# Second attention's output stored from another queue, and values kept in rows of 4 KB per partition

## What was changed

The second attention's store of `o_sb` is issued by ScalarE, on its own DMA queue, instead of by GpSimd. The first store of a round is issued at the end of ScalarE's step 42, behind that step's exponential; the second is issued at the end of the round. VectorE waits on the store's own semaphore, and GpSimd no longer waits for or frees anything about `o_sb`. The values of both attentions lie in DRAM as (group, partition, tile, column) instead of (group, token, column): a load of `v` reads 4 KB that are contiguous per partition, where it read eight rows of 512 bytes, and a projection writes its rows of 512 bytes 4 KB apart.

```diff
--- before.py
+++ after.py
@@ -287,9 +287,8 @@
                         sp.wait_ge(bank_free, b * GT + (NBANK + g + 1))
                         sp.sem_inc(passed)
                         if name == "v":
-                            rows = slice(s * CH + j * P, s * CH + (j + 1) * P)
                             for a in range(2):
-                                sp.dma_start(v_d[bass.ds(b * NG + 2 * a, 2), rows, :].rearrange("g p c -> p g c"),
+                                sp.dma_start(v_d[bass.ds(b * NG + 2 * a, 2), :, s * (CH // P) + j, :].rearrange("g p c -> p g c"),
                                              st_v[i][:, 2 * a * P:2 * (a + 1) * P].rearrange("p (g c) -> p g c", g=2))\
                                     .then_inc(stored[i], 16)
                         else:
@@ -528,7 +527,7 @@
                         pool.dma_start(q4[s][g * DH:(g + 1) * DH, :, :].bitcast(F32),
                                        q_d[(0, 0, 1, 1)[g], i, :, :].rearrange("(h d) n -> d h n", h=HG))\
                             .then_inc(in_loaded[s], 16)
-                    pool.dma_start(v[s][:, :, :], v_d[i, :, :].rearrange("(t p) c -> p t c", p=P))\
+                    pool.dma_start(v[s][:, :, :], v_d[i, :, :, :])\
                         .then_inc(in_loaded[s], 16)
 
                 load_inputs(0, 0)
@@ -999,10 +998,10 @@
         left = {"dve": m.sem("left_dve"), "act": m.sem("left_act")}
         rden_done, rden_ready, o_ready = m.sem("rden_done"), m.sem("rden_ready"), m.sem("o_ready")
         rT_ready, o_done = m.sem("rT_ready"), m.sem("o_done")
-        o_stored, o_free = m.sem("o_stored"), m.sem("o_free")
+        o_stored = m.sem("o_stored")
         NC = 5
         primed = m.sem("primed")
-        from_one = slot_done + [added_done, o_done, o_free, filled] + list(left.values()) + u_stored
+        from_one = slot_done + [added_done, o_done, o_stored, filled] + list(left.values()) + u_stored
 
         with nc.Block() as block:
 
@@ -1062,14 +1061,6 @@
                             pool.sem_inc(passed)
                             spread(s, it + (1 - s), n // 8, n % 8)
 
-                def store_o(it, s):
-
-                    pool.wait_ge(o_done, it * NT + (NQ * (s + 1) + ONE))
-                    pool.sem_inc(passed)
-                    pool.dma_start(o_d[it * 2 + s, :, :], o_sb[:, :]).then_inc(o_stored, 16)
-                    pool.wait_ge(o_stored, it * 32 + 16 * (s + 1))
-                    pool.sem_inc(o_free)
-
                 for n in range(16):
                     spread(0, 0, n // 8, n % 8)
                 for r in range(READ):
@@ -1080,9 +1071,6 @@
                         fill_beyond(it, r)
                         read_skewed(it, r)
                         spread_next(it, r)
-                        if r == NU // 2 + LAG + 2 * HG + 4:
-                            store_o(it, 0)
-                    store_o(it, 1)
                 for i in range(NADD):
                     pool.wait_ge(add_loaded[i], 16 * len(range(i, NIT * NU + READ, NADD)))
 
@@ -1095,7 +1083,7 @@
                 def load_part(s, i, n):
 
                     if n == 4:
-                        sp.dma_start(v[s][:, :, :], v_d[i, :, :].rearrange("(t p) c -> p t c", p=P))\
+                        sp.dma_start(v[s][:, :, :], v_d[i, :, :, :])\
                             .then_inc(values_loaded[s], 16)
                         return
                     dst, src, done = (q4, q_d, in_loaded) if n < 2 else (k4, k_d, keys_loaded)
@@ -1177,6 +1165,11 @@
                     act.wait_ge(o_ready, it * NT + (tt + 1))
                     act.activation(rT[:, :], oT[:, 256:384], ACT.Copy).then_inc(rT_ready, 1)
 
+                def store_o(it, s):
+                    act.wait_ge(o_done, it * NT + (NQ * (s + 1) + ONE))
+                    act.sem_inc(passed)
+                    act.dma_start(o_d[it * 2 + s, :, :], o_sb[:, :]).then_inc(o_stored, 16)
+
                 def exponential(it, u):
                     s, t, h, tt = parts(u)
                     if u >= NP:
@@ -1197,8 +1190,12 @@
                             turn_den(it, x // 4 - 2)
                         take_all(it, in_step(step))
                         exponential(it, step)
+                        if x == (NQ + 2) * HG:
+                            store_o(it, 0)
                     for tt in range(NT - 2, NT):
                         turn_den(it, tt)
+                    store_o(it, 1)
+                act.wait_ge(o_stored, 32 * NIT + ONE)
 
             @block.vector
             def _(dve):
@@ -1216,7 +1213,7 @@
                 def normalise(it, tt):
                     s, t = tt // NQ, tt % NQ
                     if t == 0:
-                        dve.wait_ge(o_free, it * 2 + (s + ONE))
+                        dve.wait_ge(o_stored, it * 32 + (16 * s + ONE))
                     dve.wait_ge(rT_ready, it * NT + (tt + 1))
                     dve.tensor_tensor(o_sb[:, t * P:(t + 1) * P], oT[:, 0:P], rT[:, :], ALU.mult)\
                         .then_inc(o_done, 1)
@@ -1899,9 +1896,9 @@
 
 
     q_d, k_d = scratch("q_parts", (2, NI, P, S)), scratch("k_parts", (2, NI, P, S))
-    v_d = scratch("values", (NI, S, P))
+    v_d = scratch("values", (NI, P, NQ, P))
     q2_d, k2_d = scratch("q2_parts", (2, NI, P, S)), scratch("k2_parts", (2, NI, P, S))
-    v2_d = scratch("values2", (NI, S, P))
+    v2_d = scratch("values2", (NI, P, NQ, P))
     bias_d = scratch("prior_bias", (B, S, S))
     o_d, o2_d = scratch("attended", (NI, P, S)), scratch("attended2", (NI, P, S))
     skew_d = scratch("position_scores", (16, P * UW))
```

## What the kernel has to compute

```python
# first attention: a bias (the prior) is added to the scores
scores = jnp.einsum('bhqd,bhkd->bhqk', Q, K) * scale
out = jnp.einsum('bhqk,bhkd->bhqd', jax.nn.softmax(scores + bias, axis=-1), V)
...
# second attention: scores by relative position are added
rel_pos = jnp.clip(pos[:, None] - pos[None, :] + MAX_LEN - 1, 0, 2 * MAX_LEN - 2)
scores_pos = jnp.einsum('bhid,ijd->bhij', Q, rel_table[rel_pos])
scores = (scores_content + scores_pos) / np.sqrt(d)
attn = jax.nn.softmax(scores, axis=-1)
out = jnp.einsum('bhij,bhjd->bhid', attn, V)
```

## Where the time went without the edit

| | before |
|---|---|
| median of 3 runs | 4935.78 us (4934.41 to 4950.67) |
| profiled execution, own time | 4954.9 us |
| its span | 4953.3 us |
| PE, DVE, ACT, POOL busy | 87%, 63%, 51%, 18% of the span |
| 2350 to 3900 us (most of the second attention): PE, DVE, ACT, POOL busy | 1392.0, 1184.8, 1102.5, 652.3 us of 1550 |
| DMA share and TensorE's granted clock there | 0.92, 0.96 |

### One profiled run, no edit

How to read it: one execution, slowest core, us unless ns; L and a number is a source line. 1 busy time by engine, 2 the same in 40 slices (tenths; PEclk the granted TensorE clock), 3 DMA queues, 4 the chain that set the end, 5 groups by cost and what they waited for, 6 DMA issues and landing times. The chain is left out here.

```text
span 4953.3 us, 112415 instructions
## 1 busy us (share of the span) xinstructions
PE 4313.4 (87%) x35412; PEld 3258.2 (66%) x35422; DVE 3121.4 (63%) x5765; ACT 2520.4 (51%) x4605; POOL 910.9 (18%) x1400
## 2 busy tenths in 40 slices
PE   6399799999899969969899898998988675899999
PEld 2177577777777757756666666666666454778777
DVE  9733488888888822338787787777877565322222
ACT  3422377877777721227777777777776444100000
POOL 2300000000000000023444344443444000000000
PEclk8799899999999989989999999999999887999999
DMA  1354554554454443369999999999998343410100
GB/s 66 128 175 165 160 133 120 140 146 126 120 142 125 125 145 119 123 183 317 307 309 310 305 322 293 314 305 297 322 296 292 135 144 114 153 39 37 65 37 13
DMA packets 347661, 887.60 MB, mean 179 GB/s; under 512 B 65619, under 2 KB 121555, under 8 KB 341779
## 3 DMA queue, kind: packets, MB, share of 16 engines
q1 hardware_dynamic: 267778, 537.96, 32.7%
q0 software_dynamic: 79248, 341.88, 23.1%
HBM read 497.55 MB, written 382.06 MB: 178 GB/s over the span
## 5 line engine op out<-in xcount | busy, mean ns | idle before, releaser
L1244 DVE CUSTOM_DVE_ANT_0 ab_scores<-ab_scores,ab_added 128x1024 f32<-128x1024 f32 x514 | 632.5, 1230 | 302.0 <-PE ab_scores L1313 247.2
L733 DVE CUSTOM_DVE_ANT_0 aa_scores<-aa_scores,aa_added 128x1024 f32<-128x1024 f32 x514 | 631.6, 1229 | 171.9 <-PE aa_scores L830 110.9
L684 ACT ACTIVATE aa_prob<-aa_scores,aa_negmax 128x1024 f32<-128x1024 f32 x514 | 573.4, 1116 | 206.3 <-DVE aa_negmax L733 196.9
L1888 PE MATMUL ex_bank<-ex_w_hi,ex_y 128*128 128x512 f32 x2048 | 639.6, 393 | 39.0 <-DMA ex_gates<-gates 25.2
L1293 PE MATMUL ab_bank<-ab_ident,ab_prob 128*128 128x128 f32 x4096 | 635.0, 278 | 26.4 <-DVE ab_probT L1262 20.4
L1186 ACT ACTIVATE ab_prob<-ab_scores,ab_negmax 128x1024 f32<-128x1024 f32 x514 | 573.2, 1115 | 118.8 <-DVE ab_negmax L1244 112.6
L1301 PE MATMUL ab_bank<-ab_r,ab_q 128*128 128x384 f32 (+2 forms) x1174 | 536.3, 466 | 94.1 <-DVE ab_r L1213 22.6
L1293 PEld LDWEIGHTS ab_bank<-ab_ident,ab_prob 128*128 128x128 f32 x4096 | 512.4, 143 | 146.8 <-DVE ab_probT L1262 33.5
L805 PE MATMUL aa_bank<-aa_ident,aa_prob 128*128 128x128 f32 x4096 | 545.4, 277 | 0.0
L805 PEld LDWEIGHTS aa_bank<-aa_ident,aa_prob 128*128 128x128 f32 x4096 | 492.3, 143 | 71.2 <-issue 3.6
L1888 PEld LDWEIGHTS ex_bank<-ex_w_hi,ex_y 128*128 128x128 f32 x2048 | 388.6, 190 | 125.1 <-issue 42.7
(11 more groups left out here) (223 smaller groups left out, 6632.1 us busy)
## 6 DMA issues: line engine op xcount, KB each, us to landing
position_scores<-ab_u_sb SPq DMA_DIRECT2D x512, 132.0 KB, 5.0
aa_added<-prior_bias SPq DMA_DIRECT2D x130, 512.0 KB, 3.9
ab_added<-position_scores POOLq DMA_DIRECT2D x128, 512.0 KB, 8.3
position_scores<-ab_u_sb SPq DMA_DIRECT2D x524, 116.0 KB, 5.5
ab_added<-position_scores POOLq DMA_DIRECT2D x128, 448.0 KB, 6.5
position_scores<-ab_u_sb SPq DMA_DIRECT2D x528, 100.0 KB, 3.8
ab_added<-position_scores POOLq DMA_DIRECT2D x131, 384.0 KB, 5.7
position_scores<-ab_u_sb SPq DMA_DIRECT2D x528, 84.0 KB, 3.5
```

The lines of the kernel that those rows point to most:

```text
L684: act.activation(prob[u % NP][:, :], scores[u % 2][:, :], ACT.Exp, bias=negmax[:, u % 4:u % 4 + 1], scale=-1.0, accum_out=den[:, tt % 2, h ...
L733: return dve.tensor_tensor_reduce(out=dst[:, lo:hi], in0=dst[:, lo:hi], in1=add, scale=-SCALE, scalar=first, op0=ALU.add, op1=ALU.min, acc ...
L1244: dve.tensor_tensor_reduce(out=dst[:, :], in0=dst[:, :], in1=added[u % NADD][:, :], scale=-SCALE, scalar=3e38, op0=ALU.add, op1=ALU.min, a ...
L1888: last = pe.matmul(bank[g % NBANK][:, :], y[s][a][:, k, r * P:(r + 1) * P], w[e][:, k, :], start=(n == 0), stop=(n == 3 * KT - 1))
```

## Forecast, written ahead of the run

The prediction took TensorE, busy 1392 of 1550 us in the second attention with VectorE and ScalarE in lockstep, as the bound. It summed 4935.8 + 42 + 2 - 6 - 5 to about 4968 us, range 4944 to 4988 us.

## On the chip

The kernel now needs 1.2% more time.

The changed kernel is slower: 5003.33 us median (4995.65 to 5012.16) against 4942.5 us (4934.41 to 4950.67) for the kernel before, run beside it. The ratio is 1.0124 with a 95% interval of 1.0094 to 1.0153, some 61 us. The forecast was 4968 us with a range up to 4988 us: the direction was right, the size was not. Times are medians over several executions; waits are read from one profiled execution of each kernel.

A forecast was written before the change was run, and what follows sets the result against it.

The forecast's parts named there:

- the store starts later than the tile was written before: Second attention, step 42: ScalarE issues the store behind its exponential ending at 2334.26, where VectorE wrote the tile at 2334.0.
- VectorE waits for all of its landing: Second attention, step 42: VectorE waits out the whole store, so the tile comes at 2339.5 instead of 2334.0.
- The size of the landing: Store of 512 KB in the second attention: 6.0 us median from GpSimd's queue, estimated at 5 us from ScalarE's.
- The start of the store: Second attention, step 42: the store starts behind ScalarE's exponential, which ends at 2334.26; VectorE's add ends at 2332.3.
- GpSimd issued the store some three steps before the tile's step: Second attention before the change: GpSimd's early issue leaves VectorE only 14.9 us of wait in eight rounds, about 1.9 each.
- Nearly all exposed: Second attention: VectorE's added wait soon stops TensorE through a ring of three banks; 5.3 us a round, 8 times, 42 us.
- the layout gives back 6 us at the first attention's start and 5 us in the second: Loads of values: fewer, longer packets cut TensorE's 29.5 us starting wait by 6 us; freed DMA time gives 5 us later.
- the round's last store costs about 2 us: End of each round of the second attention: issuing the store costs ScalarE a few tenths, about 2 us in all.
- the credit: Gain expected from the new layout of the values, 11 us: 6 at the first attention's start, 5 in the second.

## Looking back

### Why the prediction had the direction right and the size wrong

The main cause: in the middle of each round of the second attention, ScalarE issues the store of `o_sb` in the step in which VectorE wants to write into `o_sb` again, so that VectorE waits for the store's whole landing. That wait rose from 14.9 to 73.5 us in eight rounds, TensorE's wait behind it from 20.4 to 79.1 us, and the kernel's time by 61 us. With the store issued four steps earlier, all else of the change kept, the wait was zero and the kernel took 4936.8 us against 4937.24 us before.

- That the store starts later than the tile was written before, and that VectorE waits for all of its landing: right. With the values' layout put back and the store alone moved, the kernel took 1.0117 times as long as before, where the whole change took 1.0124 times. The place in the program, not the queue, is what counts: GpSimd's own queue with the store three of GpSimd's turns later gave 1.0147.
- The size of the landing is the step that failed. The forecast took the median of GpSimd's stores, 6.0 us, took 1 us off for the queue, and came to 5 us of landing and 42 us of loss. The stores in the middle of a round took 6.8 to 11.8 us in the kernel after, with a mean of 8.5 us. The figure was in the trace of before: its eight mid-round stores took 6.0 to 9.5 us, and the eight at a round's end 2.9 to 5.9 us. The median mixed the two, though only the first kind was to be waited for. Taking something off for the hardware queue had no row behind it. The mid-round landings do not depend on the queue in any way that these runs show: from GpSimd's queue 6.0 to 9.5 us before and 5.5 to 10.9 us with the store three turns later, from ScalarE's 6.8 to 11.8 us, with the DMA engines 92% busy in that stage in both the kernel before and the kernel after. The Trainium skill, page "DMA: Bandwidth & Descriptors", section "Issuing engines are not separate DMA queues", says that transfers started by ScalarE, SyncE or GpSimd run on the same 16 DMA engines and interleave there, and that starting them from several engines saves only the usually small time to start one. These mid-round landings agree. At the round's end the stores from ScalarE's queue took longer, 2.6 to 7.9 us against 2.9 to 5.9 us; there the DMA engines were also busier in the kernel after, since GpSimd no longer stands still.
- The start of the store was misjudged a little the other way. I let it begin when the exponential ends, 2.0 us after VectorE's add; it was issued 0.04 to 0.06 us after the exponential's start in all eight rounds, some 1.1 us sooner. The two errors together make the extra wait 7.3 us a round (9.2 less 1.9) where 5.3 us was forecast, or 59 us in eight rounds instead of 42. (The forecast's 5.3 us is 2334.26 + 5 - 2334.0; its "2339.5" should read 2339.3.)
- That GpSimd issued the store some three steps before the tile's step was misread: its mid-round stores went out 4.6 to 7.0 us before VectorE was ready for the tile, about two steps of 3.3 us. This and the 1.9 us still waited add up to a landing of 7.6 us at the mean, so the wait before could have told that 5 us was too little.
- Nearly all exposed: right, and now measured. With the store one step earlier the wait fell by 32.6 us and the time by 30.6 us. TensorE could not work ahead, since the next transposes need the bank that VectorE empties behind the tile.
- That the layout gives back 6 us at the first attention's start and 5 us in the second: wrong, and neither size had a row behind it. The layout alone measured 1.0007 (0.9994 to 1.002), and TensorE's wait for the first values was 29.5 us before, 29.1 us after and 27.6 us with the layout alone. There were 15,233 packets fewer, but the hardware queue's share of engine time stood at 32.7 and 32.8%. The loads of values are some 9 of that queue's 538 MB, so a small difference per byte would not show. The Trainium skill, page "DMA: Bandwidth & Descriptors", section "Specifications", gives 512 bytes as the smallest transfer at full rate. The old rows had just that size, and no run here shows a difference between them and rows of 4 KB.
- That the round's last store costs about 2 us: not separated; it is within the error of the rest. In the first round ScalarE issues that store 0.54 us after VectorE starts the group's last tile (2420.09 and 2419.55 us), and VectorE has nothing to do until 2425.88 us, when it takes TensorE's next scores.

The sum with the measured terms: 4942.5 us for the kernel before run beside it, 59 us for the store, nothing for the layout and the 2 us that were not separated, is about 5003.5 us, against 5003.33 us measured. That it fits this closely is luck, as the interval of the loss runs from 46 to 76 us. The range of 4944 to 4988 us was too narrow above because both mis-sized terms, the landing and the credit, erred to the same side, by 17 us and 11 us; the other 7 us are that the kernel before measured 4942.5 us here and 4935.78 us in the figure that the forecast started from.

### What to carry to other kernels

Moving a store to another queue changes where in an engine's order it is issued; compare that place with the first instruction that has to wait for it, and leave room for the landing. Here the buffer is full in step 38 and wanted again in step 42. A store issued in step 38 cost no wait, one in step 41 cost 40.9 us of wait in eight rounds, and one in step 42 cost 73.5 us. When a wait is priced by a transfer's duration, take the durations at that place in the program, not the median over all of its issues. And look at what the old issuer did while it waited: GpSimd standing still also kept its own reads away from the DMA engines, so a landing taken from its queue need not hold once it is free. Fewer, longer packets brought nothing that could be measured here, where rows of 512 bytes became rows of 4 KB and the hardware queue's share of DMA time did not fall.

### What was not expected of the hardware

- A DMA issued by ScalarE behind an exponential in program order, and that doesn't wait for it, goes out almost with its start: 2549.35 us against 2549.31 us, and 0.04 to 0.06 us behind it in all eight rounds.
- A store of the same 512 KB landed in anything from 2.6 to 11.8 us in one execution. The shortest had the DMA engines 19% busy in the 7 us from its issue on; the mid-round ones, 6.8 us and more, had them 93% busy or more.
- The first store from ScalarE's queue in the changed kernel took 4.66 us to issue and 11.8 us to land, where the median issue of the sixteen was 0.338 us. With the old layout the longest issue was 3.31 us, and with the store at step 38 or 41 it was 0.394 us. Why is open. In the changed kernel the first of the eight waits, 12.6 us, was also the longest; the others were 7.5 to 10.0 us. With the old layout the first, 10.65 us, was not the longest, so what the slow issue costs is not shown.
